# A six-stage decoder: gating, routing and combining laid inside the attention steps and the expert tile loops

### Which function is being tuned?

```python
x = LN(x + causal_attention_16_heads(x))
x = LN(x + cos(x @ Wv.T + bv, ctx @ Wt.T + bt))         # cosine of every token pair of a sequence, ctx is 96 wide
x = LN(x + moe_fused_top2_of_8(x))                      # second expert sees x + 0.5 * first output; own layer norm inside
x = LN(x + causal_attention_16_heads(x))
x = LN(x + cross_attention_16_heads(x, ctx))
x = LN(x + moe_top3_of_16(x))                           # gates renormalised over the three
```

### What was edited?

- The cosine sublayer is done per batch inside the steps of the first attention: batch i-3 is turned, i-4 gets its dot products, i-6 is turned again after its layer norm, i-7 gets its gate logits. Work on the context alone (`cosine_item_*`) comes in groups of four batches. The algebra is rearranged: the token projection is folded into the context side (`gw`), so that one product gives both the dot products and the token projection whose square gives the norm. The first attention has seven steps after the last batch begins instead of three.
- Logits of the last mixture layer are likewise made inside the steps of the third attention layer.
- The first half's routing and its sends (8 for the first mixture layer, 24 for the second) are laid into the last attention steps; the second half's routing is cut into small pieces (`yield`) put beside the first tiles, and its sends follow.
- The first mixture layer's rounds: first round of both halves, then second of both; write-backs, sends and fetches are ordered to match.
- Half of each combine is laid inside the tile loop. The other half of the first combine is laid inside steps 17 to 22 of the next attention; the other half of the last combine stays at the end.
- The weights come from a few wide arrays laid out on the host, already transposed; the expert pack of the second layer is loaded over that of the first after the first tile loop. Attention loops are unrolled.

Core of the diff:

```diff
+        class Beside:
+            def __init__(self, name, lo, n, moves):
+                self.lo, self.n, self.moves = lo, n, moves
+                self.last = n - 1 + max(moves)
+                self.turned = sem(name + "_turned")
+                self.kept = sem(name + "_kept")
+                self.read = sem(name + "_read")
+            def now(self, i):
+                return any(self.has(i, move) for move in self.moves)
+            def done(self, i):
+                return sum(self.now(k) for k in range(self.lo, i + 1))
+            def has(self, i, move):
+                return self.lo <= i - move < self.n
...
+                super().__init__(name, 0, B, (3, 4, 6, 7))
...
+        gates0 = Cosine("g0")
+        gates1 = Beside("g1", 2 * B, 3 * B, (3, 4))
+        first = Attention(layers, 0, B, gates0)
+        later = Attention(layers, B, 3 * B, gates1)
         routes0 = routes("r0", E0, 2)
-        moe0 = Moe("m0", pack0, E0, [Run(routes0[part], NT0, 0, True) for part in range(PARTS)]
-                   + [Run(routes0[part], NT0, 1, False) for part in range(PARTS)])
+        moe0 = Moe("m0", E0, [Run(routes0[0], NT0, 0, True), Run(routes0[1], NT0, 0, True),
+                              Run(routes0[0], NT0, 1, False), Run(routes0[1], NT0, 1, False)])
         fusing = Combine("c0")
-        later = Attention(layers, B, 3 * B, (fusing.x, NG))
...
+                    if g == 0 and p is first:
+                        cosine_item_pe(pe, gates0, i, par)
+                    if g == 2:
+                        (cosine_pe if p is first else logits_pe)(pe, p, i, par)
...
+                    if g == 1 and p is first:
+                        cosine_item_act(act, gates0, i, par)
+                    if g == 3:
+                        (cosine_act if p is first else logits_act)(act, p, i, par)
...
+                    if g == 0 and p is first:
+                        cosine_normal_dve(dve, gates0, i)
...
+                    if g == 1 and p is first:
+                        cosine_weigh_dve(dve, gates0, i)
...
+                (cosine_pool if p is first else logits_pool)(pool, p, i)
...
+            into = bank[4 + par]
+            kept = stage[:, 1 - par]
+            need(pe, c.item_kept, c.items(i))
+            need(pe, c.kept, c.done(i - 1))
+            if c.has(i, 4):
+                b = i - 4
+                if b == 0:
+                    pe.wait_ge(s_wide, 2)
+                nc.tensor.matmul(into[:, DOTS_AT:DOTS_AT + GW], kept[:, 0:128], gw[:, b, :], start=True, stop=False)
+                last = nc.tensor.matmul(into[:, DOTS_AT:DOTS_AT + GW], bv_cols[0:XH], tI[:, b, :], start=False, stop=True)
+            if c.has(i, 7):
+                last = nc.tensor.matmul(into[:, LOGITS_AT:LOGITS_AT + E0], kept[:, X1_AT:X1_AT + 128], gate_w0,
+                                        start=True, stop=True)
+            if c.norms_at(i) is not None:
+                for b in range(GB):
+                    last = nc.tensor.matmul(into[:, NORMS_AT + b:NORMS_AT + b + 1], sqT[:, bass.ts(b, 128)],
+                                            ones[0:XH, 0:1], start=True, stop=True)
+            if c.has(i, 6):
+                pe.wait_ge(c.x1, i - 5)
+                last = nc.tensor.transpose(into[:, X1_AT:X1_AT + 128], batch(i - 6), ident)
+            if c.has(i, 3):
+                pe.wait_ge(p.x, i - 2)
+                last = nc.tensor.transpose(into[:, 0:128], batch(i - 3), ident)
+            last.then_inc(c.turned, 1)
+        def cosine_act(act, p, i, par):
...
+            q, b = c.norms_at(i - 1), i - 5
+            if q is not None:
+                nc.gpsimd.tensor_tensor(tn2[:], kept[:, NORMS_AT:NORMS_AT + GB], norm_floor[:], ALU.add).then_inc(c.rt, 1)
+                pool.wait_ge(c.rt, 2 * q + 1)
+                need(pool, c.diag, q)
+                nc.gpsimd.tensor_tensor(rt[:], tn2[:], minus_half[:], ALU.pow).then_inc(c.rt, 1)
+            if c.has(i - 1, 4):
+                need(pool, c.item_kept, c.items(GB * (b // GB) + 3))
+                nc.gpsimd.tensor_tensor(rv[:, par, :], n2[:, par, :], norm_floor[:, 0:1], ALU.add).then_inc(c.rv, 1)
+                pool.wait_ge(c.rv, 2 * b + 1)
+                nc.gpsimd.tensor_tensor(rv[:, par, :], rv[:, par, :], minus_half[:, 0:1], ALU.pow).then_inc(c.rv, 1)
+                pool.wait_ge(c.rv, 2 * b + 2)
+                nc.gpsimd.tensor_tensor(cosw[:, par, :], R_all[:, bass.ts(b, 128)], rv[:, par, :].broadcast_to([128, C]),
+                                        ALU.mult).then_inc(c.weights, 1)
+            if c.has(i - 1, 7):
+                at = (i - 8) * E0
+                nc.gpsimd.tensor_tensor(logits_0[:, at:at + E0], kept[:, LOGITS_AT:LOGITS_AT + E0], gate_b0,
+                                        ALU.add).then_inc(c.read, 1)
+            if c.has(i - 1, 4):
+                pool.wait_ge(c.sum, b + 1)
+                need(pool, c.x1, b - 1)
+                nc.gpsimd.tensor_tensor(cosy[:, b % 2, :], cosw[:, par, :], batch(b), ALU.add).then_inc(c.y, 1)
...
+                t, j = tile.t, tile.j
+                if m.follows(tile.f) and j == 0:
+                    down(t - 1, late)
+                    late = None
+                    turn_quad(tile.f)
...
+            sp.wait_ge(moe0.eo, len(moe0.tiles))
+            sp.dma_start(pack[:], a["pack_1"]).then_inc(s_pack, 16)
...
+            def beside0(i, g):
+                if (i, g) == (15, 3):
+                    pe.wait_ge(first.v, B)
+                    prefix_pe(pe, routes0[0], bank[6])
+                if (i, g) == (6, 0):
+                    pe.wait_ge(s_late, LATE)
+            def beside_tiles0(t):
+                if t == 7:
+                    pe.wait_ge(routes0[0].found, 1)
+                    prefix_pe(pe, routes0[1], bank[6])
+            def beside1(i, g):
+                if (i, g) == (2 * B + 13, 0):
+                    prefix_pe(pe, routes1[0], bank[5])
+            def beside_tiles1(t):
+                if t == 8:
+                    prefix_pe(pe, routes1[1], bank[6])
+            attention_pe(pe, first, beside0)
+            pe.wait_ge(gates0.kept, gates0.done(gates0.last))
+            pe.wait_ge(s_pack, 16)
+            tiles_pe(pe, moe0, beside_tiles0)
+            pe.wait_ge(moe0.eo, len(moe0.tiles))
+            attention_pe(pe, later, beside1)
+            pe.wait_ge(gates1.kept, gates1.done(gates1.last))
+            pe.wait_ge(s_pack, 32)
+            tiles_pe(pe, moe1, beside_tiles1)
         @block.scalar
...
+            def beside_tiles0(t):
+                if t == 1:
+                    chain["picks"] = picks_dve(dve, routes0[1], rank0, logged0[1])
+                if 1 <= t <= 6:
+                    go("picks", 2)
+                if t == 8:
+                    chain["slots"] = route0_dve(dve, routes0[1], bank[6])
+                if 8 <= t <= 12:
+                    go("slots", 4)
+                for i, at in ((0, r1B.starts_at), (1, r1B.starts_at + 5)):
+                    if t == at + 4:
+                        sum0_dve(dve, fusing, i)
+                    if t == at + 10:
+                        full0_dve(dve, fusing, i)
...
+            def beside1(i, g):
+                for at, k in ((17, 2), (18, 3)):
+                    if (i, g) == (at + 1, 2):
+                        sum0_dve(dve, fusing, k)
+                    if (i, g) == (at + 3, 1):
+                        full0_dve(dve, fusing, k)
+                if (i, g) == (2 * B + 12, 1):
+                    chain["picks"] = picks_dve(dve, routes1[0], rank1, logged1[0])
+                if i == 2 * B + 12 and g > 0:
+                    go("picks", 6)
+                if (i, g) == (2 * B + 13, 1):
+                    chain["slots"] = route1_dve(dve, routes1[0], bank[5])
+                if i == 2 * B + 13 and g > 0 or i == 2 * B + 14:
+                    go("slots", 4)
+            def beside_tiles1(t):
+                if t == 1:
+                    chain["picks"] = picks_dve(dve, routes1[1], rank1, logged1[1])
+                if 1 <= t <= 6:
+                    go("picks", 3)
+                if t == 10:
+                    chain["slots"] = route1_dve(dve, routes1[1], bank[6])
+                if 10 <= t <= 16:
+                    go("slots", 3)
+                for i, at in ((0, lB.starts_at + 18), (1, lB.starts_at + 29)):
+                    if t == at + 3:
+                        sum1_dve(dve, mixing, i)
+            attention_dve(dve, first, beside0)
+            dve.wait_ge(s_pack, 16)
+            tiles_dve(dve, moe0, beside_tiles0)
+            full0_dve(dve, fusing, 1)
+            attention_dve(dve, later, beside1)
+            dve.wait_ge(s_pack, 32)
+            tiles_dve(dve, moe1, beside_tiles1)
+            for i in range(2, NG):
+                sum1_dve(dve, mixing, i)
...
+                if i == 16:
+                    pool.wait_ge(s_fill, FILLED)
+                    pool.wait_ge(routes0[0].placed, 2)
```

(154 more changed lines are left out.)

1224 lines of the change are left out of this document (574 added, 650 removed).

### What does the profiler show before the change?

One profiled execution on the slowest core, in us unless ns is written; L12 is line 12 of the kernel. 1 busy time (PEld: TensorE's weight loads), 2 busy tenths in 40 slices (PEclk: granted clock), 3 DMA queues, 4 the chain that ended last, 5 costly groups with the idle time before them and its releaser, 6 DMA issues.

```text
span 918.5 us, 17359 instructions
## 1 busy us (share of the span) xinstructions
PE 680.6 (74%) x4196; PEld 533.8 (58%) x4196; DVE 597.5 (65%) x1700; ACT 586.6 (64%) x2394; POOL 327.6 (36%) x634
## 2 busy tenths in 40 slices
PE   6999999755687910079999999999998208999200
PEld 4777777534577810057777777777776208888200
DVE  5889888364564531348888888999995723555403
ACT  4999999541354631259999999999995005666301
POOL 1132222216563335322323223233331377145473
PEclk9999999987799965579999999999998558999655
DMA  5997000002143501000000000000000014455211
GB/s 146 286 336 234 0 0 1 1 1 59 53 145 108 142 23 46 0 1 1 1 0 0 0 1 1 1 1 0 0 1 1 22 54 142 122 142 145 64 51 31
DMA packets 57455, 54.33 MB, mean 59 GB/s; under 512 B 8384, under 2 KB 52720, under 8 KB 57008
## 3 DMA queue, kind: packets, MB, share of 16 engines
q1 hardware_dynamic: 50880, 39.92, 15.1%
q0 software_dynamic: 5792, 13.41, 4.7%
q10 hardware_dynamic: 720, 0.27, 0.1%
HBM read 37.29 MB, written 27.89 MB: 71 GB/s over the span
## 4 chain that ended last, share of the span: by engine, by line
PE 26%; ACT 11%; DVE 6%; POOL 6%; issue 5%; DVEq 1%; DMA 1%; ACTq 0%; POOLq 0%
ACT probs L672 6%; PE bank L524 6%; PE bank L1157 4%; PE bank L1165 3%; PE bank L531 3%; PE bank L546 3%; POOL slot_x L1127 3%; POOL w_raw L1394 2%; ACT probsT_hi L643 2%; PE bank L522 2%; DVE neg_max L702 1%; ACT o_raw L661 1%; PE bank L1150 1%; DVE qg L730 1%; ACT probs L1196 1%
## 5 line engine op out<-in xcount | busy, mean ns | idle before, releaser
L672 ACT ACTIVATE probs<-bank,neg_max 128x128 f32<-128x128 f32 x768 | 272.5, 375 | 26.3 <-DVE neg_max L702 22.6
L524 PE MATMUL bank<-kj,qg 128*128 128x512 f32 x384 | 199.4, 601 | 0.0
L672 ACT ACTIVATION_READ_ACCUMULATOR probs<-bank,neg_max 128x1 f32 x768 | 164.0, 213 | 0.0
L702 DVE TENSOR_REDUCE neg_max<-bank 128x4 f32<-128x512 f32 x192 | 132.0, 687 | 34.2 <-PE bank L524 27.9
L708 DVE TENSOR_TENSOR probsT_lo<-bank,probsT_hi 128x512 fp32r<-128x512 f32 x192 | 132.2, 689 | 20.2 <-ACT probsT_hi L643 17.9
L782 POOL TENSOR_TENSOR v_pad<-v_f,zero_row 128x64 fp32r<-128x64 f32 x96 | 28.9, 322 | 281.7 <-DVE v_f L739 275.5
L531 PE MATMUL bank<-ident,probs 128*128 128x128 f32 x768 | 119.0, 277 | 4.9 <-ACT probs L672 4.1
L1196 ACT ACTIVATE probs<-bank,probs 128x128 f32<-128x128 f32 x276 | 86.0, 364 | 53.8 <-PE bank L1157 53.8
L643 ACT ACTIVATE probsT_hi<-bank 128x512 fp32r<-128x512 f32 x192 | 118.4, 617 | 0.5 <-PE bank L531 0.5
L546 PE MATMUL bank<-probsT_hi,v_pad 128*128 128x256 f32 x384 | 109.5, 366 | 0.0
L1157 PE MATMUL bank<-x1T,probs 128*128 128x128 f32 x552 | 90.4, 289 | 10.1 <-DVE probs L1214 7.4
(11 more groups left out here) (217 smaller groups left out, 1191.1 us busy)
## 6 DMA issues: line engine op xcount, KB each, us to landing
slot_x<-in_zeros SPq DMA_DIRECT2D x2, 2560.0 KB, 27.6
xq<-slot_x SPq DMA_DIRECT2D x18, 256.0 KB, 3.3
slot_y<-eo SPq DMA_DIRECT2D x18, 256.0 KB, 2.4
slot_x<-in_empty SPq DMA_DIRECT2D x2, 1056.0 KB, 17.0
pack<-in_L_ffn_W SPq DMA_DIRECT2D x1, 2048.0 KB, 12.9
xq<-slot_x SPq DMA_DIRECT2D x6, 264.0 KB, 3.6
xq<-slot_b SPq DMA_DIRECT2D x6, 256.0 KB, 3.3
slot_b<-eo SPq DMA_DIRECT2D x6, 256.0 KB, 2.6
```

Source lines behind the costliest of these rows:

```text
L524: nc.tensor.matmul(bank[slot(g, 2)][:], qg[:, par, g, :], kj[:, par].rearrange("p a b -> p (a b)"), start=not layer.causal, stop=True).the ...
L672: ins = nc.scalar.activation(probs[:, g, j, :], bank[slot(g, 2)][:, j * 128:(j + 1) * 128], ACT.Exp, bias=neg_max[:, g, j:j + 1], accum_ou ...
L702: nc.vector.reduce_max(neg_max[:, g, :], sc, AX, negate=True).then_inc(p.max, 1)
```

### What were the times without the change?

| | |
|---|---|
| time, median of 3 | 923.19 us (921.42 to 924.81) |
| the profiled execution | 920.5 us, span 918.5 us |
| PE busy | 680.6 us, 74% |
| DVE busy | 597.5 us, 65% |
| ACT busy | 586.6 us, 64% |
| POOL busy | 327.6 us, 36% |
| mean granted PE clock | 0.87 of full speed |

### What was expected?

PE, ACT and DVE nearly fill the attention steps; between them most engines wait, and the change fills those gaps. 0 - 35 - 30 + 8 - 12 = -69 us, plus 3, gives about 856 us, 80% range 815 to 892.

### Faster or slower?

About level: a run takes 0.46% more time than it did.

The changed kernel takes 926.26 us (median of 19, 922.87 to 929.83) against 922.00 us before (median of 19, 920.12 to 925.02): ratio 1.0046, 95% interval 1.0033 to 1.0058. A gain of 66 us was forecast; the kernel became slower by some 4 us. The profiled execution was the slowest of the 19, 929.83 us with a span of 927.8 us, so the two traces differ by 9.3 us (927.8 less 918.5), about twice the difference of the medians (4.3 us).

What follows compares the result with a forecast made beforehand.

Steps and rivals of the forecast that it cites:

- The first tile loop: First mixture layer's tiles: a hole of about 15 us before the second run, plus 8 us of combine stall; +23 us.
- The second tile loop: Last mixture layer's tiles: the second half's sends leave a hole of some 8 us; +8 us.
- The cosine stage: Batch 15 to first tile: 70 us stage emptied, about 20 us charged for last drain steps; -50 us.
- The combine gap: Last tile to batch 16: some 65 us without PE, 10 us charged at the end; -55 us.
- the second attention: Batches 16 to 31: two groups of the first combine laid into these steps cost 12 us; +12 us.
- the third attention: Batches 31 to 47: sends filling POOL in the last steps charged 12 us, plus 3 us for logits and stray waits; +15 us.
- the second routing: Batch 47 to first tile: half the chain and sends go under the last attention steps; -42 us.
- the tail: End of the kernel: the 24 fetches stay but start about 12 us earlier; -12 us.
- The other side: Attention: in-order queues add 3 us to each of 48 steps, ending near 1000 us; slower given 0.04.

### Why was the prediction wrong?

The prediction was 856 us in a range of 815 to 892; the kernel took 926.26. The direction was wrong too. Below, a stretch is the time between two fixed points of the traces (start of a batch, first or last ReLU of a tile loop), and each forecast is the term of the prediction for it, as a change against the kernel before.

**The step that failed.** The change moves half of each combine (gather the experts' results, weight, normalise) into the tile loops. The prediction priced that at 8 us of stall in the first loop and at nothing in the second; it cost 44.2 us in the loops. With nothing changed but these pieces put behind the loops, the first loop fell from 128.1 to 106.2 us and the second from 127.5 to 105.2, the gap and the tail outside grew by 23.6 us, and the kernel took 906.21 us, 20 us less than with them inside and 1.7% less than the kernel before (0.9829, interval 0.9810 to 0.9849).

**The main cause of the outcome.** The change empties the gaps between stages as planned, by 142.6 us, and gives all of it back: 69.5 us to the attention steps, 77.9 us to the two tile loops and 4.4 us to a later start. The attention part was foreseen (62 us), that of the tile loops was not (31 us), and the combine pieces are the largest part of it. In the loops the cost is more than the added work, which is 15.7 us on DVE and 10.4 us on ACT: engines that execute in order stand at a combine piece whose input isn't there yet, ACT 7.73 us for a gather, DVE 9.65 us for an addition on POOL. How the rest of the 44.2 us divides was not measured. These pieces are not the only thing on which gain or loss hangs: two changes of order in the first loop alone, told below, also bring the kernel under the 922 us of before, to 915.03 and 916.75 us. With the pieces behind the loops and the second half's sends earlier it took 898.01 us, so 42 us of the distance to 856 remain.

**The first tile loop, forecast +23, measured +42.6.** The forecast had a hole of 15 us for the second half's sends and 8 us for one stall. The hole was 21.1 us, because the sends stand behind all fifteen write-backs on POOL and the first tile then still waits for landing, load and turn. Issuing them after ten write-backs made the hole 11.0 us and the kernel took 916.75 us. The combine pieces cost 21.9 us in this loop (128.1 against 106.2), not 8: ACT stood 7.7 us for gathers, and behind that three more pauses of 3.8 to 4.5 us stand between the ReLUs of two tiles.

**The second tile loop, forecast +8, measured +35.3.** This is the largest miss. Only the sends' hole was seen, and it was small as forecast (6.0 us). The combine pieces were not priced in this loop at all, and took 22.3 us of it (127.5 against 105.2), 14 of them in one hole where DVE waited for a POOL addition behind 24 gathers. The remaining 13 us (105.2 less 92.2) hold the sends' hole and the routing pieces; they were not taken apart by a run.

**The cosine stage, forecast -50, measured -32.4.** The prediction charged about 20 us for the last drain steps, which was too small. From batch 15 on, seven steps of chains across engines still follow, and the first tile comes 53.6 us after batch 15 starts. The trace shows PE busy 11.01 of 24 us there at a clock of 0.50. A good part of the miss is again order on POOL: the first half's eight sends were laid into three of these steps, ahead of POOL's part of the cosine chain, and DVE waited 5.80, 5.82 and 3.45 us for that part where it waited 0.92 us in a step without sends. By these rows the sends cost an estimated 12 us of the 17.6 us missed; no run moved them. With the +37.0 us in the steps, and without counting the later start, laying the cosine sublayer into the attention lost 4.6 us instead of winning 15.

**What held.** The price of work in full steps: +35 forecast, +37.0 measured for the cosine sublayer, since PE is the full engine (two products made twice added 1.2 us of work to a step and 1.2 us to its time). Over these steps PE was busy 140.57 us before and 174.53 us after. The combine gap (-55 forecast, -62.0), the second attention (+12, +14.6), the third attention (+15, +17.9), the second routing (-42, -39.2), the tail (-12, -9.0). In the third attention it is not PE's work, which grew by 3.5 us (143.34 to 146.85): two steps near the end, with routing pieces in them, took 14.2 and 15.3 us where 8.8 and 9.1 us had been before. The first combine's two groups inside attention do pay: taken out as well, the kernel took 920.26 us instead of 906.21.

**The other side.** The strongest way to a slower kernel was told as every attention step growing by 3 us through waits on POOL or DVE, with an end near 1000 us. The queues in order were the right thing to fear, but mainly in the wrong place: the tile loops and the drain, not every step. The first attention's steps did grow by some 3 us, but by PE's own work.

**The order of rounds.** Both kernels run the first round of both halves and then the second. It fitted the kernel before, whose second half was routed before the first tile. Once that routing comes during the first tiles, this order needs the second half first thing. With both rounds of one half first, the kernel took 915.03 us, some 11 us less, though two holes of 12.2 and 11.3 us remain.

**The later start.** The prediction had nothing for it, and it stood in all runs of the changed kernel (16.6 to 17.2 us to batch 0 against 12.7). The first copy on POOL, which the first matmul needs, came at 4.78 us before and at 10.13 us after:

```profile
4.78 0.52 POOL L772 COPY xs<-x_all 128x128 f32<-128x128 f32 x2 [4.35 <-DMA ident<-in_ident]
```

```profile
10.13 0.29 POOL L752 COPY xs<-x_all 128x128 f32<-128x128 f32 x1 [9.70 <-DVE causal_r L1666]
```

POOL's program now waits, ahead of everything, for the constants that DVE makes from the wide arrays; before, it waited only for the first loads. No run changed this back.

Left open: what the routing pieces alone cost in the loops (the second loop is still 13 us longer than before with the combine pieces out).

### What carries over to other kernels?

Before a piece of one stage is laid between the iterations of another, price it twice: by its work on the engine that is full there, and by the time at which its last input arrives against the time at which its engine comes to it. On an engine that executes in order, a piece placed too early stops everything behind it; the same combine pieces cost 44 us in the tile loops and 24 us outside, while two like them in the attention steps, whose gathers had been issued long before, cost 13 us there and saved 28 outside. Look at what a queue of gathers or scatters stands in front of, too: an addition that needs the first half of them waits for all. The Trainium skill, page "PSUM — Partial Sum Buffer", section "Engine vs sequencer instructions", calls the queues of ACT, DVE and POOL strictly first in, first out; the traces agree, with DVE standing 9.65 us behind one addition.

### What did the runs show of the hardware that was not expected?

In an unbroken series on POOL an indirect DMA was issued every 1.25 to 1.26 us, 0.94 to 0.96 of it busy and 0.30 of issue, whether it sent rows or gathered them; only the first ones of a series took longer, up to 1.53 us. In this kernel eight sends are thus 10 us and 24 gathers 30 us, which makes their order on the one engine a matter of tens of microseconds.
